# Value projection and attention output in 32-column blocks, with the tokenizer, routing and loads of each image put in another order

**Profiler page.** The page is one execution under the profiler, slowest core; times in us unless marked ns, Lnnn a source line. Parts: engine busy times, 40 slices in busy tenths (PEclk is TensorE's granted clock), DMA queues, the critical chain, the costliest instruction groups (busy, mean ns, idle before and its releaser), DMA issues. The chain is left out here.

```text
span 3127.5 us, 60530 instructions
## 1 busy us (share of the span) xinstructions
PE 2890.1 (92%) x19420; PEld 2650.0 (85%) x19420; DVE 2233.0 (71%) x5450; ACT 1432.5 (46%) x3197; POOL 1297.7 (41%) x1954
## 2 busy tenths in 40 slices
PE   3799999999999999999999999999999995999980
PEld 2799999999999999999999999999999994878770
DVE  4467777777777777777777777777777764777775
ACT  0244444444444444444444444444444442656554
POOL 2433333333333333333333333333333332466665
PEclk8699999999999999999999999999999997999995
DMA  5442222222222222222222222222222301777768
GB/s 189 142 144 83 81 81 81 81 81 81 81 81 81 81 81 81 81 81 81 81 81 81 81 81 81 81 81 81 81 81 81 123 8 56 258 269 265 268 205 330
DMA packets 122693, 354.63 MB, mean 113 GB/s; under 512 B 20256, under 2 KB 59680, under 8 KB 118304
## 3 DMA queue, kind: packets, MB, share of 16 engines
q1 hardware_dynamic: 94032, 308.07, 28.3%
q0 software_dynamic: 13248, 36.72, 3.1%
q10 hardware_dynamic: 15344, 9.00, 1.0%
HBM read 298.66 MB, written 110.76 MB: 131 GB/s over the span
## 5 line engine op out<-in xcount | busy, mean ns | idle before, releaser
L485 PE MATMUL bank<-score_weights_or_pooled,x_image 128*128 128x64 f32 x4096 | 511.9, 269 | 0.0
L485 PEld LDWEIGHTS bank<-score_weights_or_pooled,x_image 128*128 128x128 f32 x4096 | 497.0, 192 | 0.0
L704 ACT ACTIVATE score_weights_or_pooled<-bank 128x512 f32<-128x512 f32 x448 | 356.1, 827 | 304.4 <-PE bank L515 298.0
L515 PEld LDWEIGHTS bank<-attn_spread,x_turned 128*128 128x128 f32 x4096 | 477.5, 196 | 2.3
L515 PE MATMUL bank<-attn_spread,x_turned 128*128 128x64 f32 x4096 | 479.3, 278 | 0.0
L1010 DVE BATCH_NORM_STATS2 bn_pixels<-x_turned 128x6 f32<-128x256 f32 x1024 | 373.0, 413 | 95.7 <-ACT x_turned L704 84.8
L704 ACT ACTIVATE x_turned<-bank 128x512 f32<-128x512 f32 x512 | 302.2, 597 | 244.3 <-PE bank L474 243.6
L817 ACT ACTIVATE attn_exp<-bank,minus_max 128x256 f32<-128x256 f32 x512 | 238.7, 474 | 193.0 <-DVE minus_max L1074 193.0
L474 PE MATMUL bank<-ident,x_image 128*128 128x128 f32 x2048 | 311.1, 275 | 1.3 <-DVE score_weights_or_pooled L1004 1.3
L904 DVE TENSOR_REDUCE feats<-x_image 128x64 f32<-128x1024 f32 x256 | 303.7, 1208 | 5.8 <-DMA x_image<-in_x 5.8
L592 PE MATMUL bank<-k,q_masked 128*128 128x256 f32 x1024 | 278.5, 394 | 3.4 <-ACT attn_exp L817 3.3
(11 more groups left out here) (266 smaller groups left out, 5683.9 us busy)
## 6 DMA issues: line engine op xcount, KB each, us to landing
x_image<-in_x SPq DMA_DIRECT2D x128, 1024.0 KB, 5.1
layer_weights<-expert_weights_split SPq DMA_DIRECT2D x111, 512.0 KB, 6.1
rows_by_expert<-spare_rows SPq DMA_DIRECT2D x206, 264.0 KB, 5.1
rows<-rows_by_expert SPq DMA_DIRECT2D x37, 528.0 KB, 6.7
sums<-expert_sums SPq DMA_DIRECT2D x8, 2048.0 KB, 23.3
expert_weights_split<-q_masked SPq DMA_DIRECT2D x18, 512.0 KB, 3.1
out_dram<-sums ACTq DMA_DIRECT2D x8, 1024.0 KB, 5.8
bias<-in_eb SPq DMA_DIRECT2D x37, 128.0 KB, 4.5
```

Source lines behind the costliest of these rows:

```text
L485: last = mm(banks[2 + q % 2][:, (g % GPQ) * SH:(g % GPQ + 1) * SH], pixels(c, g), G[:, c, g * LPG:(g + 1) * LPG, :], start=(c == 0), stop= ...
L515: last = mm(banks[i % 2][:, (g % GPQ) * SH:(g % GPQ + 1) * SH], XT[:, g, c * P:(c + 1) * P], A[:, g, :, :], start=True, stop=True)
L704: return act.activation(out, in_, ACT.Copy)
```

**Old kernel.**

| | before |
|---|---|
| time, median of 3 runs | 3131.47 us (3129.03 to 3134.62) |
| the profiled execution's own time | 3129.82 us |
| its span | 3127.5 us |
| TensorE matmul busy | 2890.1 us (92%), 19420 instructions |
| TensorE weight load busy | 2650.0 us (85%) |
| VectorE busy | 2233.0 us (71%) |
| ScalarE busy | 1432.5 us (46%) |
| GpSimd busy | 1297.7 us (41%) |
| mean share of the 16 DMA engines' time in the stretch 1500.00 to 1578.10 us | 23% (81 GB/s) |

**Computes.**

```python
# tokenizer: feats = mean of the 16 pixels of a patch, unf = the 16 pixels of each patch
q = _ln(reduce_feats, ln_q_w, ln_q_b) @ Wq.T
kv = _ln(unf, ln_kv_w, ln_kv_b) @ Wkv.T
attn = softmax(einsum('bhpd,bhpnd->bhpn', q * scale, k))
aggre = einsum('bhpn,bhpnd->bhpd', attn, v)
h = reduce_feats + aggre @ proj_w.T + proj_b
# attention of the layer, x = h
q, k, v = split(normed @ W_qkv.T, 3)
gate = sigmoid(x @ W_gate.T + b_gate)
attn = softmax(einsum('bhid,bhjd->bhij', q, k) * D ** (-0.5))
out = einsum('bhij,bhid->bhjd', attn, v) * gate
h = _layernorm(h + x + out @ W_final.T + b_final)
# experts
rh = relu(h @ router_w1 + router_b1)
top_w, top_i = top_k(softmax(rh @ router_w2 + router_b2), 2)
h = _layernorm(h + combined(experts(h), top_i, softmax(top_w)))
```

**Change tried.**

`aggregate` and `attn_out` take only the 32 columns of a head as the weight and write the 32 rows of that head in the output; the loop over the heads is now inside the one over the parts of the sum, so that successive matmuls write to different blocks of 32 rows. The masked copies of weights and values go, and with them the setting to zero. The 128x1024 blocks that `feats` is summed from are loaded a second time into two buffers of their own, and the sums of image t+2 begin in the turn of image t. The routing's matmuls of an image stand at the end of the turn of its attention, in another PSUM bank, with only the ranking and placing left to the next turn. The values are made at pair 8 in place of pair 1, in bank 5. The turning of feats, and the chain of the next image's queries, stand earlier in the turn's last part. GpSimd splits all the expert weights ahead of image 0. For image 0, all constants are loaded ahead of the image. The second and third stages are as before.

```diff
-            WQ, WKs, WVm = sb(one, "wq", CH, C), sb(one, "wk_stacked", HEADS, C, dtype=F32R), sb(one, "wv_masked", CH, HEADS, P)
+            WQ, WKs, WV = sb(one, "wq", CH, C), sb(one, "wk_stacked", HEADS, C, dtype=F32R), sb(one, "wv_turned", CH, C)
...
+            XF = sb(one, "feats_pixels", 2, PIX // QUARTERS)
...
-            V, VS = sb(one, "v", LH, HEADS, D), sb(one, "v_scaled_masked", LH, HEADS, P)
+            V, VS = sb(one, "v", LH, HEADS, D), sb(one, "v_scaled", LH, HEADS, D)
...
-            SPLITS = (6, 10, 13)
+            SPLITS = 8
+            FEATS = QUARTERS * CH
...
                 def load_quarter(t, q):
 
                     wait(sp, s_made, at(t, QUARTERS, q + 1 - QUARTERS))
-                    wait(sp, feats_summed, at(t, QUARTERS, q + 1 - QUARTERS))
                     sp.dma_start(X[:, :, q * QP:(q + 1) * QP],
                                  x_img[t, :, :, q * QP:(q + 1) * QP]).then_inc(x_loaded[q], 16)
+
+                def load_feats(t, ahead, steps):
+
+                    for k in steps:
+                        wait(sp, feats_summed, at(t, FEATS, ahead * FEATS + k - 1))
+                        sp.dma_start(XF[:, k % 2, :], x_img[ahead:][t, :, k % CH, k // CH * QP:(k // CH + 1) * QP]).then_inc(feats_loaded[k % 2], 16)
...
                 def aggregate(t, m):
                     if m == 0:
                         wait(pe, z_taken, at(t, 2 * QUARTERS, 2 * QUARTERS))
-                    for j in range(HPC):
-                        for c in range(CH):
-                            last = mm(halved(4)[:, m, :], WVm[:, c, m * HPC + j, :], Z[:, c, m * HPC + j, :],
-                                      start=(j == 0 and c == 0), stop=(j == HPC - 1 and c == CH - 1))
+                    for c in range(CH):
+                        for j in range(HPC):
+                            h = m * HPC + j
+                            last = mm(halved(4)[j * D:(j + 1) * D, m, :], WV[:, c, h * D:(h + 1) * D], Z[:, c, h, :],
+                                      start=(c == 0), stop=(c == CH - 1))
                     last.then_inc(agg_made, 1)
...
                 def attn_scores(a, h):
                     if h == 0:
                         wait(pe, ak_taken, at(a, CH, CH))
-                    elif h == 1:
-                        wait(pe, av_taken, at(a, 1, 1))
-                    else:
+                    elif h >= 2:
                         wait(pe, as_exped, at(a, HEADS * LH, (h - 1) * LH))
                     wait(pe, qm_ready, at(a, HEADS, h + 1))
...
                 def attn_out(a, m):
-                    for j in range(HPC):
-                        for i in range(LH):
-                            last = mm(banks[6 + m][:, 0:LOC], VS[:, i, m * HPC + j, :], EX[:, m * HPC + j, i, :],
-                                      start=(j == 0 and i == 0), stop=(j == HPC - 1 and i == LH - 1))
+                    for i in range(LH):
+                        for j in range(HPC):
+                            last = mm(banks[6 + m][j * D:(j + 1) * D, 0:LOC], VS[:, i, m * HPC + j, :], EX[:, m * HPC + j, i, :],
+                                      start=(i == 0), stop=(i == LH - 1))
                     last.then_inc(ao_made, 1)
...
-                def image(t, a, r, more=True):
+                def image(t, a, r, more=True, after=True):
 
                     T, B, ROUTE = t is not None, a is not None, r is not None
                     if T: make_g(t, range(0, 2))
                     if B: turn_h0(a)
                     if T: make_g(t, range(2, 4))
-                    if ROUTE: turn_h1(r)
                     if T: make_g(t, range(4, 5))
                     if B: attn_gate(a)
                     if T: make_g(t, range(5, 6))
-                    if ROUTE: router(r)
                     if B: turn_n(a)
                     if T: make_g(t, range(6, 8))
-                    if ROUTE: logits(r)
                     if B: attn_q(a)
                     for p in range(PAIRS):
                         if T:
                             turn_pair(t, p)
                             if p: score_pair(t, p - 1)
                             if p == 11: turn_scores(t, 0, r)
+                            if p == 14: turn_probs(t, 0)
                         if B:
                             if p == 0:
                                 if T: g_taken(t, 5)
                                 attn_k(a)
-                            if p == 1: attn_v(a)
+                            if p == 8: attn_v(a)
                             if p in SCORE_SLOTS: attn_scores(a, SCORE_SLOTS.index(p))
-                        if ROUTE and p == 5: prefix(r)
-                    if T:
-                        score_pair(t, PAIRS - 1)
-                        turn_probs(t, 0)
+                        if ROUTE and p == 1: prefix(r)
+                    if T: score_pair(t, PAIRS - 1)
+                    if T and more: turn_feats(t + 1)
                     if B:
                         attn_out(a, 0)
                         attn_out(a, 1)
-                    if T: turn_scores(t, 1, r)
                     if T:
                         pool_pixels(t, range(0, 2))
+                        turn_scores(t, 1, r)
+                        pool_pixels(t, range(2, 3))
+                        if more: turn_qn(t + 1)
+                        pool_pixels(t, range(3, 4))
                         turn_probs(t, 1)
-                        pool_pixels(t, range(2, 4))
+                        if more: make_q(t + 1)
+                    if B: attn_final(a)
                     if T:
                         pool_pixels(t, range(4, 6))
-                        if more: turn_feats(t + 1)
+                        if more: stack_q(t + 1, range(0, 2))
                         pool_pixels(t, range(6, 8))
-                    if B: attn_final(a)
+                    if B: turn_h1(a)
                     if T:
-                        if more: turn_qn(t + 1)
                         aggregate(t, 0)
-                        if more: make_q(t + 1)
                         aggregate(t, 1)
-                        if more: stack_q(t + 1, range(0, 2))
+                        if more: stack_q(t + 1, range(2, 4))
                         project(t)
-                        if more: stack_q(t + 1, range(2, 4))
+                    if B:
+                        router(a)
+                        logits(a)
...
-                def sum_feats(t, q, c):
-
-                    wait(dve, x_loaded[q], at(t, 16, 16))
-                    wait(dve, r_turned, at(t, 1, 0))
-                    ins = dve.tensor_reduce(R[:, c, q * LPQ:(q + 1) * LPQ], X[:, c, q * QP:(q + 1) * QP].rearrange(
-                        "p (l n) -> p l n", n=N2), AX.X, ALU.add)
-                    if c == CH - 1:
-                        ins.then_inc(feats_summed, 1)
-
-                for q in range(QUARTERS):
-                    for c in range(CH):
-                        sum_feats(0, q, c)
+                def sum_feats(t, steps):
+
+                    for k in steps:
+                        wait(dve, feats_loaded[k % 2], at(t - 1, 16 * QUARTERS, 16 * (k // CH + 1)))
+                        wait(dve, r_turned, at(t, 1, 0))
+                        dve.tensor_reduce(R[:, k % CH, k // CH * LPQ:(k // CH + 1) * LPQ], XF[:, k % 2, :].rearrange(
+                            "p (l n) -> p l n", n=N2), AX.X, ALU.add).then_inc(feats_summed, 1)
...
                 def scale_v(a, m):
-                    for j in range(HPC):
-                        h = m * HPC + j
-                        ins = dve.tensor_tensor(VS[:, :, h, j * D:(j + 1) * D], V[:, :, h, :],
-                                                esum[:, h, :].unsqueeze(2).to_broadcast([P, LH, D]), ALU.mult)
+                    for l in range(LH):
+                        ins = dve.tensor_tensor(VS[:, l, heads, :], V[:, l, heads, :],
+                                                esum[:, heads, l].unsqueeze(2).to_broadcast([P, HPC, D]), ALU.mult)
                     ins.then_inc(vs_ready, 1)
...
-                def image(t, a, r, more=True):
+                def image(t, a, r, more=True, after=True):
                     T, B, ROUTE = t is not None, a is not None, r is not None
                     if T: tstep.start(t)
                     if B: astep.start(a)
                     if B: norm_h0(a, t)
-                    if T:
-                        for i in G_DVE:
-                            take_g(t, i)
-                    if ROUTE: softmax_logits(r)
+                    if ROUTE: compare(r)
+                    if T: take_g(t, G_DVE[0])
+                    if ROUTE: rank_experts(r)
+                    if T: take_g(t, G_DVE[1])
+                    if ROUTE: choose(r)
                     for p in range(PAIRS):
                         if T and p == 10: scale_scores(t, 0)
                         if T and p == 12: softmax_shift(t, 0)
@@ -1176,60 +1204,65 @@
```

(131 more changed lines are left out.)

100 lines of the change are left out of this document (53 added, 47 removed).

**After the run.** Faster: a run takes 6.6% less time than it did.

The kernel after takes 2929.54 us (median of 4 runs, 2914.03 to 2932.33) against 3131.07 us before: the ratio is 0.9343, with a 95% interval from 0.9313 to 0.9372. The forecast was 2928 us. The profiled execution is the fastest of the four, 2914.03 us with a span of 2912.0; a fifth on record took 2922.39 us. What is read from this trace is thus of an execution 15.5 us faster than the median.

A forecast was written before the change was run, and what follows sets the result against it. TensorE was taken to bound the image loop, busy 77.57 of 78.10 us a turn. Saving 6.4 less 0.4 us over 32 turns gives 192 us, start and end at most 10 more: 2928 us, range 2835 to 3010.

The forecast's parts named there:

- The half overlap: In attn_out and aggregate, about half the matmul work overlaps: 17 steps of 216 ns, 3.7 us per group, saving 6.4 us a turn.
- The cost of the new waits: In each turn, TensorE's wait for the router's logits (some 0.8 us) and later VectorE answers cost 0.4 us net.
- Full overlap: In attn_out and aggregate, all four heads' matmuls overlap, leaving a quarter and saving 10.4 us a turn: about 2850 us.
- The start and the end: Outside the 32 turns at 6.0 us, the start and the last turns gain a further 10 us at most.
- strongest way to the slower side: Blocks run one after another at 216 ns; logits wait and block-size switching cost 1 us a turn: 3155 us.

**Why the prediction was right, and what in it was wrong.**

**The cause.** The kernel went from 3131 to 2930 us because matmuls that write different blocks of 32 output rows run side by side, four at a time: 32 records (two for each float32 matmul) end in 1.93 us in place of about 7.1, in both groups that were changed, the value projection and the attention output. With weights of 128 columns put back in the new order, and nothing else but the loop order that goes with them, the kernel took 3206.4 us and a turn of the loop over the images 80.60 us in place of 71.4: the blocks are worth 9.2 us in each turn. With weights of 32 columns whose outputs all go to one block it took 3214.8 us, so narrow weights by themselves gain nothing.

**The half overlap: wrong.** The prediction took each float32 matmul's two records as bound to one another in the same block, so that only one record of a head could run beside the next head's: 17 steps of 216 ns for 32 records, and 6.4 us saved a turn. The runs show 8 steps, and both groups save 9.9 us a turn. The assumption that failed is that TensorE starts matmuls in the order of the program. With the heads in the outer loop, where the first four records all belong to one block, four matmuls still start within 44 ns, and the kernel takes 2929.0 us, as with the heads inside. The Trainium skill (TensorE: Matmul & The Clock Gate, Part 3) says that matmuls start and end strictly in the program's order; across blocks the start times here do not fit that. The same part gives 2.38 times for three column blocks at 512 columns; here four give 7.1 / 1.93 = 3.7 times at 256. Full overlap was named as the way to the faster side, with about 2850 us; but by the prediction's own terms, 10.4 less 0.4 us in each of 32 turns and 10 us more, it gives about 2800 us, below its range.

**The cost of the new waits: wrong, and nearly as much the other way.** The prediction took 0.4 us a turn net, for the wait for the router's logits and for later answers of VectorE. With the blocks undone, the new order is 2.5 us a turn slower than the old, 80.60 against 78.13. Its rows are waits of TensorE behind single copies that ScalarE makes out of PSUM: 0.56 us for the logits, and 0.64 for the turned tokens and 0.8 for the score weights at the head of the turn, where the routing's matmuls used to stand between and 0.4 us was waited; the last two were not in the sum. Idle time grows by 1.9 us by all this. The other 0.6 us are counted as busy; the likely reason is that a record lasts 379 ns but steps every 216, and that nothing overlaps its end where a wait follows. With the blocks, 0.46 us for the scaled values comes on top, some 0.7 with such an end. 9.9 less 2.5 less 0.7 is the 6.7 us a turn that was measured; 6.4 less 0.4 was the 6.0 that was forecast.

**The start and the end: wrong in their parts, and different from one execution to the next.** 10 us at most were expected to be gained there. In the traces, GpSimd stands 28 us behind the store of a split weight, since SyncE has a load ahead of that store that waits for VectorE; image 0's rstd comes late by it, and its queries 9.5 us later than before. The turn of image 0 is then 27.3 us shorter, 88.44 to 61.15, since GpSimd's splits stand ahead of its work for the image and not between its parts (TensorE waits 2.7 us for scores there and not 13.2) and the granted clock is 0.75 in place of 0.69; how this divides between the two was not tried. With 8.6 us of the next turn and 4.5 lost at the end, start and end bring 8.6 us over what two usual turns bring. But this is the fastest execution. In another trace of the same speed in its turns, the turn of image 0 takes 66.70 us at a clock of 0.68, and the same sum comes out near 0.

**Luck.** The median of 2929.5 us lies 1.5 us from the forecast by cancelling terms: the overlap saves 3.5 us a turn more, the waits cost 2.8 more, and the start and end, by an estimate, take back some 4 us in place of bringing 10. That estimate: 31 turns of 6.6 to 6.7 us, as the two traces have them, are about 206 us, and the medians differ by 201.5.

**What the prediction had not seen at all** is why the order had to change with the blocks. It treated the reordering as a small cost; its strongest way to the slower side was that the blocks would not overlap. In fact the blocks alone in the old order make the kernel 11% slower, 3474.5 us: TensorE then waits 1.55 and 2.57 us for VectorE around the shortened attention output, and the granted clock falls from full to half (2.4 to 1.2 GHz) for some 31 of each turn's 89.3 us. Two runs show that the gap is the cause. In that kernel, useless matmuls in the gap, 3.9 us a turn, bring the clock back to full and the time to 3012.5 us, 74.6 us a turn. In the kernel after, turning the second half's scores before and not after 3.7 us of pooling makes one wait of 3.4 us, and with it half clock for 17 or 20.5 us a turn and 3295.6 us. The placing of that single transpose is worth 366 us. So the new order, which costs 2.5 us a turn without the blocks, is needed with them: it puts useful work where the gap would be, and is 3.2 us a turn faster than the old order with the gap filled (71.4 against 74.6).

**Left open.** The four runs of the kernel after span 18 us where those of before span 6. Two traces of kernels with the same turns lie 11.0 us apart, and 5.6 of these stand in the turn of image 0, where the granted clock differs (0.75 and 0.68), and 2.9 behind the loop; what makes the clock of that turn differ is open, and the slower executions of the kernel after have no trace. Versions with the new order but the routing's matmuls back at the head of the turn, which may win part of the 2.5 us, or with the store of the split weights ahead of the load that holds it up, were not tried.

**What to carry to other kernels.**

Where float32 matmuls fill their 128 columns with zeros to place 32 useful ones, write blocks of 32 output rows in their place: four ran side by side here, with the loop over the blocks inside or outside. But a shorter group reaches its producers earlier, so before shortening TensorE's work, list the results it waits for right behind and put other matmuls there. A wait of 2 to 3 us right behind another cost far more than its length here: read the granted clock of the stretch after it, and if it is half, test with useless matmuls in the gap whether the gap is the cause.

**What the runs showed of the hardware that was not expected.**

- TensorE starts a matmul ahead of earlier ones when its block of 32 output rows is free and theirs is not: starts 0, 13, 31 and 44 ns apart from records that stand 4 apart in the program, 0, 7, 14 and 20 ns where they stand 2 apart.
- The overlap of four float32 matmuls of 256 columns, each from its own moving tensor of 128 partitions, costs nothing that can be seen: 379 ns a record and one step every 216 ns, as in one block.
- Waits of 1.55 and 2.57 us, 1.1 us of matmuls apart, or 0.47 and 3.39 us, made the granted clock fall to half for 17 to 31 us in the turns shown; TensorE was busy without a gap for nearly all of that time. A single wait of 1.4 us in each turn, with the gap filled, did not in any turn of the loop.
- Shorter waits, 0.24 to 0.64 us in each turn of the kernel after, left the clock at full in nearly all of them. Two stretches of some 3.4 us at half stand in the loop of its trace, right behind waits of 0.56 and 0.4 us that stand in the other turns too; what is different in these two is open. The first of them:

```profile
299.90:303.40 3.50, 3.09 (x10) 2.40 (x10) 0.96 (x4) 3.50 (x6) 1.86 (x3) 0.51 0.00 0
```
